# Spread SyncE's loads over a pair's steps, and evict the first q groups before the second half of x

### What does this kernel compute?

```python
def block(x):                      # (8, 32, 32, 768), 32 groups, 12 heads of 64
    qkv = group_norm(x) @ qkv_w.T + qkv_b
    q, k, v = ...                  # per head, 1024 tokens x 64
    bias = einsum(q, rel_h)[..., :, None] + einsum(q, rel_w)[..., None, :]
    attn = softmax(q @ k.T * 64 ** -0.5 + bias)
    return x + (attn @ v) @ proj_w.T + proj_b
```

### Which lines change?

It has two parts. In the projection, VectorE normalises the second half of x after the low eviction of the fourth group instead of before the first one; ScalarE's high part of it follows the fifth eviction, and VectorE's low parts follow evictions six to eleven. The sixth split of the weights for k moves behind the second eviction. In attention, SyncE's loads of a pair get another order and three new waits on finished steps.

```diff
@@ -188,6 +188,8 @@
 
         AHEAD = CB + 2
         SPLIT_V_AT = BANKS + 1
+        STAGES_UNDER = (CB - 1, CB - 1, CB, CB)
+        SECOND_HALF_AT = SLOTS
 
         def sync(sp):
 
@@ -289,9 +291,6 @@
                 split_x_hi(k)
             for c in range(CB):
                 split_kv_hi(c)
-
-            act.wait_ge(x_normed, CB + 1)
-            nc.scalar.activation(x_hi[:, 1], x_raw[:, :, HALF:T], ACT.Identity).then_inc(x_hi_done, 1)
             for m, (kind, h, g) in enumerate(order):
                 r = rank[m]
                 s = r % SLOTS
@@ -302,14 +301,19 @@
 
                     act.wait_ge(group_done, m + 1)
 
+                    if r < SLOTS:
+                        act.wait_ge(kv_lo_done, STAGES_UNDER[r])
                     if r == 0:
-                        act.wait_ge(kv_lo_done, CB)
                         act.wait_ge(bias_in, 16)
 
                     if r == CB:
                         act.wait_ge(bias_scaled, 1)
                     nc.scalar.activation(placed(out_hi[:, s, :].bitcast(F32R), g), as_blocks(ps[:, m % BANKS, :], g), ACT.Identity,
                                          bias=bias[:, g:g + 1]).then_inc(hi_out, 1)
+
+                    if r == SECOND_HALF_AT:
+                        act.wait_ge(x_normed, CB + 1)
+                        nc.scalar.activation(x_hi[:, 1], x_raw[:, :, HALF:T], ACT.Identity).then_inc(x_hi_done, 1)
 
                     if SPLIT_V_AT <= r < SPLIT_V_AT + CB:
                         split_kv_hi(CB + r - SPLIT_V_AT)
@@ -411,13 +415,8 @@
                     split_x_lo(k - 1)
             split_x_lo(CB - 1)
 
-            normalise(0, x_raw[:, 0:CPH, HALF:T])
-            normalise(1, x_raw[:, CPH:CB, HALF:T]).then_inc(x_normed, 1)
-            for c in range(CB):
+            for c in range(CB - 1):
                 split_kv_lo(c)
-
-            dve.wait_ge(bias_in, 16)
-            nc.vector.tensor_scalar(bias[:, CB:QK], bias[:, CB:QK], SCALE, None, ALU.mult).then_inc(bias_scaled, 1)
             for m, (kind, h, g) in enumerate(order):
                 r = rank[m]
                 s = r % SLOTS
@@ -434,10 +433,19 @@
                                                                    placed(out_hi[:, s, :], g)[:, b], ALU.add, ALU.subtract)
                         lower.then_inc(lo_out, 1)
 
-                    if r < CB:
+                    if r == 1:
+                        split_kv_lo(CB - 1)
+                    if r == SECOND_HALF_AT - 1:
+                        normalise(0, x_raw[:, 0:CPH, HALF:T])
+                        normalise(1, x_raw[:, CPH:CB, HALF:T]).then_inc(x_normed, 1)
+
+                        dve.wait_ge(bias_in, 16)
+                        nc.vector.tensor_scalar(bias[:, CB:QK], bias[:, CB:QK], SCALE, None, ALU.mult).then_inc(bias_scaled, 1)
+                    k = r - SECOND_HALF_AT - 1
+                    if 0 <= k < CB:
 
                         dve.wait_ge(x_hi_done, CB + 1)
-                        nc.vector.tensor_tensor(x_lo[:, 1, r, :], x_raw[:, r, HALF:T], words(x_hi[:, 1, r, :]),
+                        nc.vector.tensor_tensor(x_lo[:, 1, k, :], x_raw[:, k, HALF:T], words(x_hi[:, 1, k, :]),
                                                 ALU.subtract).then_inc(x_lo_done, 1)
                     if SPLIT_V_AT <= r < SPLIT_V_AT + CB:
                         split_kv_lo(CB + r - SPLIT_V_AT)
@@ -937,22 +945,18 @@
                 if more and n > 0:
                     load_pair(n + 2, (n + 2) % 3)
                 if another:
+                    sp.wait_ge(s_done, SCORES * n + 2)
                     load_crossed(n + 1, 1 - s)
                 if more:
+                    store_h(n + 2, s, 0)
+                    shift_h(n + 2, s, 0)
 
                     sp.wait_ge(tile_done, TILES * (n + 1) + 1)
                     sp.wait_ge(k_copied, 2 * (n + 1))
                     sp.wait_ge(k_crossed_copied, 2 * (n + 1))
                     load_max_operands(n + 2, s)
                 if another:
-                    load_h_rows(n + 1, 1 - s, 0)
-                    load_h_rows(n + 1, 1 - s, 1)
-                if 1 < n < STORED + 2:
-                    store_o(n - 2)
-                if more:
-                    store_h(n + 2, s, 0)
-                    shift_h(n + 2, s, 0)
-                if another:
+                    sp.wait_ge(s_done, SCORES * n + 6)
                     if n > 0:
 
                         sp.wait_ge(pv_done, KB * n)
@@ -966,6 +970,9 @@
                     store_w(n + 2, s)
                     shift_h(n + 2, s, 1)
                     load_w(n + 2, s)
+                if another:
+                    load_h_rows(n + 1, 1 - s, 0)
+                    load_h_rows(n + 1, 1 - s, 1)
                 if n == NPAIR - 1:
                     sp.wait_ge(pv_done, KB * n)
                     sp.wait_ge(w_rows_in, W_ROWS_IN * NPAIR)
@@ -975,6 +982,10 @@
                         load_wp(k)
                 if more:
                     load_h_high(n + 2, s)
+                if another:
+                    sp.wait_ge(s_done, SCORES * n + 10)
+                if 1 < n < STORED + 2:
+                    store_o(n - 2)
                 if another:
                     load_q_y(n + 1, 1 - s)
                     load_w_high_y(n + 1, 1 - s)
```

### What does the profiler show before the change?

One profiled execution on the slowest core, in us unless ns is written; L12 is line 12 of the kernel. 1 busy time (PEld: TensorE's weight loads), 2 busy tenths in 40 slices (PEclk: granted clock), 3 DMA queues, 4 the chain that ended last, 5 costly groups with the idle time before them and its releaser, 6 DMA issues.

```text
span 519.9 us, 5815 instructions; the slowest of 8 cores (508.4 to 519.9 us)
## 1 busy us (share of the span) xinstructions
PE 484.5 (93%) x2066; PEld 324.2 (62%) x2066; DVE 296.2 (57%) x394; ACT 293.7 (56%) x315; POOL 205.2 (39%) x91
## 2 busy tenths in 40 slices
PE   4998999999989979997997899898999999998997
PEld 4876888789989954553553445444544544555886
DVE  4896332221288763755573647464766663998511
ACT  1473331442756578886886768677886567841000
POOL 0530000000000017971986278619874995850000
PEclk9898999999999999998997989799999999999999
DMA  7947775959947957878586958695779235516221
GB/s 226 318 129 240 168 198 137 262 169 213 251 103 167 221 134 138 200 131 147 137 152 113 210 122 159 97 221 133 166 140 238 51 89 119 140 32 241 99 85 61
DMA packets 54708, 82.60 MB, mean 159 GB/s; under 512 B 25764, under 2 KB 32612, under 8 KB 53432
## 3 DMA queue, kind: packets, MB, share of 16 engines
q1 hardware_dynamic: 50960, 74.70, 59.1%
q10 hardware_dynamic: 3720, 7.54, 7.7%
HBM read 44.29 MB, written 27.61 MB: 138 GB/s over the span
## 4 chain that ended last, share of the span: by engine, by line
PE 59%; DMA 22%; DVE 12%; issue 3%; ACT 2%; SPq 2%; ACTq 0%; DVEq 0%
PE ps_qkv L484 19%; PE ps_o L1642 11%; PE ps_s L1623 10%; PE ps_y L1813 8%; DMA biased_x<-h_rows 7%; PE aux L1582 7%; DMA biased_y<-h_rows 4%; DVE prob_sum L1346 3%; DVE half_max L1363 3%; DMA out_slots<-qkv_w_t 2%; DMA q_pair<-q_lo_d 2%; DMA shared<-offs_low 2%; PE aux L1685 1%; DMA x_raw<-x_in_key_order_t 1%; DMA v<-v_d 1%
## 5 line engine op out<-in xcount | busy, mean ns | idle before, releaser
L1023 POOL TENSOR_TENSOR prob_sum<-prob_sum,prob 128x1024 f32<-128x1024 f32 x66 | 163.2, 2490 | 32.8 <-ACT prob L1237 32.0
L1363 DVE TENSOR_REDUCE half_max<-aux 128x1 f32<-128x512 f32 x160 | 108.2, 687 | 66.9 <-PE aux L1582 66.1
L1237 ACT ACTIVATE prob<-ps_s 128x1024 f32<-128x1024 f32 x96 | 96.9, 1025 | 52.1 <-PE ps_s L1623 49.7
L1642 PE MATMUL ps_o<-prob,v 128*64 128x512 f32 x384 | 94.9, 616 | 2.3 <-DMA v<-v_d 2.3
L1582 PE MATMUL aux<-shared 128*128 128x512 f32 x160 | 69.7, 451 | 5.6 <-DMA shared<-offs_low 2.8
L1623 PE MATMUL ps_s<-q_pair,k_crossed 128*128 128x512 f32 x192 | 64.6, 415 | 1.4 <-ACT prob L1237 1.4
L484 PE MATMUL ps_qkv<-x_hi,w_hi_qk 128*128 128x512 f32 x144 | 57.2, 402 | 2.8 <-DVE out_slots L432 2.8
L1582 PEld LDWEIGHTS aux<-shared 128*128 128x128 f32 x160 | 31.0, 201 | 44.8 <-issue 24.8
L484 PE MATMUL ps_qkv<-x_hi,w_lo_qk 128*128 128x512 f32 x144 | 56.1, 394 | 0.0
L484 PE MATMUL ps_qkv<-x_lo,w_hi_qk 128*128 128x512 f32 x144 | 55.9, 393 | 0.0
L1001 POOL MEMSET ones<- 128x64 f32 x1 | 0.2, 152 | 139.5 <-DMA v_d<-out_slots 139.5
(11 more groups left out here) (98 smaller groups left out, 712.0 us busy)
## 6 DMA issues: line engine op xcount, KB each, us to landing
out_slots<-qkv_w_t SPq DMA_DIRECT2D x18, 384.0 KB, 7.0
x_raw<-x_in_key_order_t SPq DMA_DIRECT2D x12, 256.0 KB, 7.7
q_hi_d<-out_slots SPq DMA_DIRECT2D x12, 256.0 KB, 3.9
q_lo_d<-out_slots SPq DMA_DIRECT2D x12, 256.0 KB, 4.9
k_hi_d<-out_slots SPq DMA_DIRECT2D x12, 256.0 KB, 3.0
k_lo_d<-out_slots SPq DMA_DIRECT2D x12, 256.0 KB, 3.8
q_pair<-q_hi_d SPq DMA_DIRECT2D x6, 512.0 KB, 5.8
q_pair<-q_lo_d SPq DMA_DIRECT2D x6, 512.0 KB, 8.0
```

Of the source, the lines that this page charges most:

```text
L1023: nc.gpsimd.tensor_tensor(prob_sum[:, e, :], prob_sum[:, e, :], prob[:, e, kb % SLOTS, :], ALU.add).then_inc(sums[e], 1)
L1237: nc.scalar.activation(prob[:, e, kb % SLOTS, :], ps_s[:, e, :], ACT.Exp).then_inc(exp_done, 1)
L1363: nc.vector.reduce_max(half_max[:, t:t + 1], aux[:, BANK[t] * HALF:(BANK[t] + 1) * HALF], AX_X).then_inc(max_done, 1)
L1642: mm = nc.tensor.matmul(ps_o[own[e], cols], v[s][:, kb, own[e]], prob[:, e, kb % SLOTS, cols], start=(kb == 0), stop=(kb == KB - 1))
```

### What were the times without the change?

| what | value |
|---|---|
| median of 3 runs | 520.28 us (518.32 to 535.05) |
| profiled execution, time and span | 521.74 us, 519.9 us (slowest core; cores 508.4 to 519.9) |
| TensorE busy | 484.5 us, 93% |
| VectorE, ScalarE, GpSimd busy | 57%, 56%, 39% |
| chain that ended last | PE 59%, DMA 22%, DVE 12%; `biased_x<-h_rows` 7%, `biased_y<-h_rows` 4% |

### What happened to the run time?

The edit cost 2.8% of the run time.

The changed kernel took 537.2 us (median of 5 runs) against 520.64 us for the kernel before, 1.028 times as long (95% interval 1.022 to 1.034).

A forecast was written before the change was run, and what follows sets the result against it. TensorE, busy for 93% of the span, was taken to bound the kernel; 520.3 us less 3.5 (projection), 4.7 (waits) and 3 (slow clock), plus 2 (traffic moved back), gave 511 us, range 501 to 521.

The forecast's parts named there:

- Projection, 3 to 4 us forecast: First projection: normalisation and one split leave the chain before the first eviction; TensorE's 2.80 us wait vanishes, 3 to 4 us.
- The crowd in the first step: Attention, a pair's first step: with only q_pair loaded there, 4.7 us of reload waits and some 3 us slow clock go.
- The 2 us charged for the traffic moved back: Attention, last steps: h_rows and the store of o stand just ahead of traffic biased_y and shared wait for; costs 2 us.
- The way to the other side: Attention: moved loads delay the offsets' serial chain in four pairs, 3 us each plus slow clock; 533 us; over-2% loss 0.07.

### Why was the prediction wrong?

**The main cause.** Two loads were moved out of a pair's first step into the one serial chain that has little slack: the offsets' store to DRAM, their shifted fetch, and the copy of their high parts into `shared`, on which the first row maximum in a pair's last step waits. 512 KB of k_max (the keys for the row maxima), now issued with v just ahead of the store, stretch the step from store to fetch from 4.0 to 7.1 us; 256 KB of `h_rows` (offsets that go into the score operands `biased_x` and `biased_y`), now issued just ahead of the copy, stretch its landing from 6.6 to 9.6 us. TensorE's wait for `shared` grew from 0.8 to 16.0 us a core (means over the eight cores). With both loads put back and the rest of the change kept, the kernel took 0.985 times the time of the kernel before (0.981 to 0.990), against 1.028 as changed; with the two moves alone, in the kernel before, it took 1.0485 (1.028 to 1.069).

**Projection, 3 to 4 us forecast: right in kind.** The prediction expected TensorE's wait at the first evictions to vanish once the normalisation of x's second half and one weight split no longer stand ahead of them. That wait, 2.80 us, disappeared, and the first exponential came 2.0 us earlier on core 7, 5.2 on core 4 and 3.3 in the mean. The projection half alone took 0.998 times the time before (0.992 to 1.004), so its gain shows in the trace and is too small for the runs to tell.

**The crowd in the first step, 4.7 us of waits and 3 us of clock: the waits went, the clock came back only without the two moves.** The prediction held that SyncE's loads in a pair's first step delay ScalarE's reloads of `h_rows` (2.8 MB by its count, of which 0.5 MB is the store of o and not a load). In the changed kernel the waits for `biased_x` and `biased_y` together fell from 9.8 to 0.6 us a core, but the granted clock did not rise. With both loads put back it did: on cores 4 to 7 it averaged 0.98 in attention before, 0.96 as changed and 0.995 with the loads back (on another chip). That kernel shows that the forecast gain was there: 1.5% less time, where 511 against 520.3 us would have been 1.8%. There k_max and `h_rows` still go out behind the new wait for a later step, and so outside the crowd, but ahead of the chain.

**The 2 us charged for the traffic moved back: the step that failed.** The prediction looked for the harm at `biased_y` and `shared` from `h_rows` and the store of o, and set it at 2 us in all. `biased_y` got better. `shared` cost 15.2 us more of waiting a core, because the larger term was not counted: k_max moved from the first step to just ahead of a store that others wait for. 3.1 us at the store and 3.0 at the copy make some 6 us in each of four pairs, and only the little slack of the chain came off it (four waits of 4 us in the mean).

**The way to the other side was the one that happened.** The prediction named, as its strongest way to a loss, a delay of the serial store, shift and load of the offsets in four pairs, with TensorE stalled before the last step. It priced this at 3 us of delay and as much slow clock in each pair, about 533 us, and gave a loss of over 2% a chance of 0.07. The mechanism and the size were right: against the kernel with both loads put back, the waits for `shared` are 15.0 us longer, 3.8 us a pair, and the lower clock is worth some 10 us (an estimate: 0.995 to 0.96 over 280 us of attention). What was wrong was the weight. The trace before already showed a wait of 2.8 us for `shared` in one pair of core 7, that is, a chain with no slack left there. That row should have been read as a limit on what may be put ahead of the chain, and the load that lands ahead of its first link should have been looked for in the diff.

**Slow clock behind the new waits.** Over the whole span the granted clock of cores 4 to 7 fell from 0.983 to 0.974 in the median. TensorE's timeline on core 7 of the changed kernel shows it at one wait, and windows of the same core around it (us, then busy time of PE, PEld, DVE, ACT and POOL, then granted clock, DMA share and GB/s) show the clock:

```profile
274.37 0.63 PE L1634 MATMUL ps_s<-q_pair,k_crossed 128*128 128x512 f32 x2
...
282.53 0.76 PE L1593 MATMUL aux<-shared 128*128 128x512 f32 x1 [4.47 <-DMA shared<-offs_low]
283.09 1.05 PE L1634 MATMUL ps_s<-q_pair,k_crossed 128*128 128x512 f32 x2
```

```profile
272.00:277.50 5.50, 5.40 (x24) 3.01 (x22) 4.24 (x7) 3.15 (x3) 2.94 (x2) 1.00 1.25 153
283.00:287.00 4.00, 4.00 (x11) 3.03 (x10) 1.64 (x3) 1.02 (x1) 0.86 (x1) 0.50 0.34 49
288.00:292.00 4.00, 4.00 (x18) 1.15 (x18) 1.82 (x2) 3.93 (x4) 3.81 (x2) 1.00 0.74 190
```

Two score matmuls take 0.63 us before the wait of 4.47 us and 1.05 us after it; the granted clock goes from 1.00 to 0.50, from 2.4 to 1.2 GHz, for at least 4 us and is back at 1.00 by 288 us. The Trainium skill, in "TensorE: Matmul & The Clock Gate", section "HAM oscillation — how this bites in real kernels", tells the same of waits for transfers, that the work behind them starts at the low clock; these rows agree.

**How the loads ahead hold the chain up.** In pair 1 on core 7 the store of the changed kernel was issued 0.57 us later than before, at 257.40 us, and landed after 9.6 us instead of 5.0. The issues of that stretch show what stood ahead of it (KB each, us from issue to landing). Before:

```profile
v<-v_d SPq DMA_DIRECT2D x1, 512.0 KB, 5.5
h_d<-offs_low SPq DMA_DIRECT2D x1, 192.0 KB, 5.0
```

After:

```profile
shared<-k_hi_d SPq DMA_DIRECT2D x1, 512.0 KB, 7.4
v<-v_d SPq DMA_DIRECT2D x1, 512.0 KB, 9.5
h_d<-offs_low SPq DMA_DIRECT2D x1, 192.0 KB, 9.6
```

Before, v was issued at 254.22 us and landed at 259.7, and the store landed at 261.9. In the changed kernel k_max was issued at 254.73 us and landed at 262.1, v landed at 264.9, and the store at 267.0. In this pair, in both kernels, the store reports its end 2.1 us after the last load ahead of it. The Trainium skill, in "DMA: Bandwidth & Descriptors", section "Queues, rings and completion order", says that on each DMA engine descriptors of a ring are taken in order, and that the increment of a semaphore lands only after every earlier write of that engine. By that rule a store issued behind 1 MB of loads (k_max and v) reports its end only when they are through; the landings on core 7 agree. Whether the order in the queue does it or the traffic of these bytes as such is not separated: the loads were only tried earlier, and a load at the same moment from another engine's queue was not tried.

**The sum of the loss.** On cores 4 to 7, attention, from the first to the last exponential, took 280.2 us in the mean instead of 265.9, 14.3 us longer. TensorE's waits in it grew by 11.0 us, from 16.1 to 27.1: 17.2 more for `shared`, 8.4 less for `biased_x` and `biased_y`, 2.7 more in short waits for the offsets' copies, and small ones. The lower clock, 0.96 instead of 0.98, is worth some 5 us more by estimate. Attention began 2.8 us earlier, and the spans of these cores grew by 11.2 us in the mean. The medians of the two kernels, which go by the slowest core, differ by 16.6 us; why the slowest core lost more than the mean stays open.

### What carries over to other kernels?

Before moving a load later in a queue to thin out a crowd, find the serial chain of transfers that shares the queue, read its slack from the waits at its end, and count every byte that now stands ahead of one of its links: here 512 and 256 KB cost 3 us each in every pair. Where two moves draw on the same slack, test them together as well as alone: k_max moved alone cost 0.9%, both in the same kernel 4.8% (2.8 to 6.9). In this kernel the two loads did no such harm when they were held back by a wait but still issued ahead of the chain; to put them behind it was not tried.

### What had not been expected of the hardware

A store of 192 KB took 9.6 us to land instead of 5.0 after a load of 512 KB had been put 2.7 us ahead of it in the queue, though no engine's wait in that trace is put down to that load. A reload of 128 KB from one part of SBUF to another took 6.8 us from issue to landing in the median of pairs 1 and 2 before (235 to 300 us of core 7), and 11.46 us in the longest that the chain of that core shows. It took 12.99 us on core 1 of the kernel before with both loads moved, where the loads of that pair were issued together; the chain that ended last on that core shows it:

```profile
409.38 12.99 DMA biased_x<-h_rows
```
